# Attention with decomposed relative positions on one core: where the tiles of the row maximum stand in the order of a pair of heads

## The chip, the core and the metric

The kernel runs on one core of a Trainium2 chip. The metric is the device time of one execution in microseconds (us). TensorE (PE) does the matrix products, with its weight loads (PEld) overlapping them; VectorE (DVE), ScalarE (ACT) and GpSimd (POOL) do the elementwise work; SyncE (SP) issues most of the DMAs.

## The reference

The kernel computes one attention layer in the manner of a vision transformer, over 8 images of 32 x 32 positions and 768 channels, with 12 heads of 64:

```python
x_n = group_norm(x, 32 groups)
q, k, v = split(x_n @ qkv_w.T + qkv_b)                    # per image and head: 1024 x 64 each
rel_h = einsum('bnhwc,hkc->bnhwk', q, table_h)            # 32 offsets by row
rel_w = einsum('bnhwc,wkc->bnhwk', q, table_w)            # 32 offsets by column
scores = q @ k.T * 64 ** -0.5 + rel_h[..., :, None] + rel_w[..., None, :]
out = softmax(scores) @ v
y = x + out @ proj_w.T + proj_b
```

## The kernel before

There are three phases: the projection to q, k and v; the attention (`attend`); the projection of the output. The change is in the attention, which takes 48 **pairs** of heads one after another (`NIT`, 8 images of 6 pairs). The order of the work is written out by hand, once for each engine, and the engines meet in semaphores only.

**A pair on TensorE** is 8 **steps**, one for each block of 128 keys (`step`). A step of pair n holds, in this order: 8 score products in float32r (`score`, line 1103: for each of the two heads 4, two of them `ps_s<-q_pair,k_crossed` and two `ps_s<-q_biased,k_biased`, 512 queries each); 4 products of probabilities and values of the block before (`values`, line 1117: the profile counts 8, as each is two passes); and 4 products with few rows that begin the scores of the next block (`local_scores`, line 1085). The local ones run side by side, and one of them is where I count a step to begin.

**The row maximum.** The softmax subtracts an approximate row maximum, found ahead of the exponentials by a product of its own. For a pair that is 32 **tiles** of 128 queries by 512 keys (`max_tile`, line 1065). VectorE reduces each (`row_max`, line 907, `half_max<-aux`). The tiles go to two banks of PSUM, called t0 and t1 (`aux`), so that a tile waits for the reduction of the tile before it in its bank. When all 32 are reduced, `negate_max` takes the maximum of both halves (line 913), TensorE transposes it (`transpose_max`, line 1071, into bank 0), and VectorE negates it (line 918, `mx_t`). SP then copies `mx_t` to where the first scores of the next pair read it.

The tiles of pair n + 1 stand between the scores of pair n. The table `FILL` says where: it has an entry for each step, with (place, what) in it. Places 0 to 7 are ahead of the eight score products, place 8 is behind the last, ahead of the values, and **place 9 is behind the values, ahead of the local products**. What is t0 or t1 (a tile and its bank) or c0 to c3 (offsets of pair n + 2, two products each, line 1043). Step 5, for example, has a tile in the places 0, 2, 4, 6, 8 and 9; step 7 has none.

**The other engines in a pair.** ScalarE takes the exponential of each head's scores (`exp`, line 815, two in a step) and does the copies and roundings between them: `copy_q` behind step 5, `w_high` (line 755: w's rounding, which writes rows of `q_max` that the tiles read) of head 0 behind step 6 and of head 1 behind step 7. GpSimd adds the probabilities up (line 697, two sums in each of the steps 1 to 7, `prob_sum<-prob_sum,prob`, both inputs in SBUF). VectorE ends a pair with `negate_max(n + 1)` and `normalise(n - 1)` (line 932, `o<-raw,rec`, also with both inputs in SBUF).

The first tile of a pair waits for four semaphores: `max_in`, `q_max_copied`, `w_hi_done` and `max_t_done`. The last of these is what line 918 of the pair before signals.

Of the kernel before, what the change touches and what calls it, by code (L numbers as in the profile page):

```python
# [38 lines left out]
NIT = B * NPAIR  # L39
CB = C // P  # L40
KB = T // P
# [333 lines left out]
def attend(nc, qk_hi, qk_lo, v_pairs, rel_tables, one_hots, local_hots, identity, h_scratch, h_shifted, w_scratch, den_scratch,  # L375
# [17 lines left out]
    with ExitStack() as ctx:  # L393
# [75 lines left out]

        FILL = (((0, 't0'), (2, 't1'), (4, 't0'), (6, 't1'), (8, 't0'), (9, 't1')),
# [6 lines left out]
        PER_STEP = [sum(what[0] == "t" for _, what in fill) for fill in FILL]  # L479
        FIRST_TILE = [sum(PER_STEP[:kb]) for kb in range(KB + 1)]  # L480
        BANK = [int(what[1]) for fill in FILL for _, what in fill if what[0] == "t"]

        WP_AT = ((), (), (0, 1), (2, 3), (4,), (5,), (), ())
        FIRST_AT = ((), (), (), (), (0, 1), (2,), (3, 4), (5,))
        BEHIND_DEN = 9

        BEHIND_OFFS = {15: 3}
        BEFORE_OFFS = {0: 6, 1: None, 2: None, 3: None}
        MEMSETS = 3

        LOCAL_IN = 16 * 4
# [13 lines left out]
        def last_in_bank(bank, t):  # L505

            return max((i for i in range(t) if BANK[i] == bank), default=None)

# [4 lines left out]
        def before(n, end):  # L513

            return not isinstance(n, int) or n < end
# [185 lines left out]
        def scalar(act):  # L701
# [47 lines left out]
            def w_high(n, s, heads=(0, 1)):  # L749

                act.wait_ge(w_in, 32 * n + 16)
                if positive(n - 1):
                    act.wait_ge(tile_done, TILES * (n - 1))
                for e in heads:
                    nc.scalar.activation(by_row(q_max[s][w_rows, e, :]), w_raw[:, e], ACT.Identity).then_inc(w_hi_done, 1)
# [61 lines left out]
            def pair(n, i):  # L817
                s = i % 2
                more = before(n, NIT - 2)
                for kb in range(KB):  # L820
                    if kb == 2 and more:
                        copy_offs(n + 2, 1)
                    exp(n, kb, 0)
                    if kb == 1 and more:
                        copy_offs(n + 2, 0)
                    if kb == 3 and more:
                        copy_offs(n + 2, 3)
                    if kb == 5 and positive(n):
                        store_reciprocals(n - 1)
                    if kb == 6 and positive(n):  # L830
                        spread_reciprocals(n - 1)
                    exp(n, kb, 1)
                    if kb == 0 and before(n, NIT - 1):
                        copy_k(n + 1, 1 - s)
                    if kb == 0 and positive(n):
                        copy_output(n - 1)
                    if kb == 1 and positive(n):
                        copy_denominators(n - 1)
                        store_denominators(n - 1)
                    if kb == 2 and more:  # L840
                        copy_offs(n + 2, 2)
                    if kb == 2 and positive(n):
                        load_denominators(n - 1)
                    if kb == 3 and before(n, NIT - 1):
                        copy_k_crossed(n + 1, 1 - s)
                    if kb == 4 and more:
                        copy_q_max(n + 2, s, (i + 2) % 3)
                    if kb == 5 and before(n, NIT - 1):
                        copy_q(n + 1, 1 - s, (i + 1) % 3)
                    if kb == 6 and more:  # L850
                        w_high(n + 2, s, (0,))
                    if kb == 7 and more:
                        w_high(n + 2, s, (1,))
                    if n == NIT - 1:
                        for k in WP_AT[kb]:
                            copy_wp(k)
                        for k in FIRST_AT[kb]:
                            out_first.split_hi(act, k)
# [3 lines left out]
        def vector(dve):  # L862
# [86 lines left out]
                                     AX_X).then_inc(max_done, 2)  # L949
            dve.wait_ge(memsets, MEMSETS)  # L950
            negate_max(0)

            def pair(n, i):
                more = before(n, NIT - 2)
                last = isinstance(n, int) and n == NIT - 1

                t = 0

                def tiles(count):
                    nonlocal t  # L960
                    if before(n, NIT - 1):
                        for _ in range(count):
                            row_max(n + 1, t)
                            t += 1

                def low(e, half):
                    if before(n, NIT - 1):
                        w_low(n + 1, 1 - i % 2, e, half)

                def offs_rest(c):  # L970
                    if more:
                        h_low(n + 2, c)

                for kb in range(KB):
                    if kb == 0:
                        tiles(5)
                        low(0, 0)
                        tiles(1)
                    elif kb == 1:
                        tiles(2)  # L980
                        offs_rest(0)
                        tiles(1)
                        low(0, 1)
                        low(1, 0)
                    elif kb == 2:
                        tiles(1)
                        offs_rest(1)
                        tiles(1)
                        low(1, 1)
                        tiles(1)  # L990
                        offs_rest(2)
                    elif kb == 3:
                        tiles(2)
                        offs_rest(3)
                        tiles(1)
                    elif kb == 4:
                        tiles(5)
                        if positive(n):
                            invert_denominators(n - 1)
                        tiles(1)  # L1000
                    elif kb == 5:
                        tiles(6)
                    elif kb == 6:
                        tiles(5)
                    elif kb == 7:
                        pass
                    if last and kb > 0:
                        last_sum(kb)
                        for k in WP_AT[kb]:
                            split_wp(k)  # L1010
                        for k in FIRST_AT[kb]:
                            out_first.split_lo(dve, k)
                if before(n, NIT - 1):
                    negate_max(n + 1)
                if positive(n):
                    normalise(n - 1)
            pairs(dve, pair)
# [9 lines left out]
        def tensor(pe):  # L1027
# [138 lines left out]
            def step(n, i, kb):  # L1166

                s = i % 2
                t = FIRST_TILE[kb]
                more = before(n, NIT - 2)  # L1170

                def fill(place):
                    nonlocal t
                    for at, what in FILL[kb]:
                        if at == place and what[0] == "t" and before(n, NIT - 1):
                            max_tile(n + 1, 1 - s, t)
                            t += 1
                        if at == place and what[0] == "c" and more:
                            offsets(n + 2, int(what[1]), (i + 2) % 3)
                place = 0  # L1180
                for e in range(2):
                    for j in range(2):
                        for half in range(2):
                            fill(place)
                            score(n, i, e, kb, j, half)
                            place += 1
                fill(place)
                if kb > 0:
                    values(n, s, kb - 1)
                elif positive(n):  # L1190
                    values(n - 1, 1 - s, KB - 1)
                fill(9)
                if kb == 1 and positive(n):
                    denominators(n - 1)
                if kb == KB - 2 and before(n, NIT - 1):
                    transpose_max(n + 1)
                if kb < KB - 1:
                    local_scores(n, s, kb + 1)
                elif before(n, NIT - 1):
                    local_scores(n + 1, 1 - s, 0)  # L1200

            def pair(n, i):
                for kb in range(KB):
# [267 lines left out]
```

## Time and profile before

| what | us |
|---|---|
| median of 3 runs (lowest, highest) | 3945.17 (3943.79, 3946.03) |
| the profiled execution: its own time | 3944.56 |
| its span, from the first to the last instruction | 3942.8 |
| PE busy in the span | 3850.3 (98%) |
| DVE, ACT, POOL busy | 2029.7, 2032.7, 1635.9 |

The mean granted TensorE clock is 0.991 of full speed. Spans and starts in the rows below are of the profiled execution, in us from its first instruction.

### The profile page before, as it was taken

Reading aid. Unit: us, or ns where it says so; the run is one execution under the profiler, and the core shown is the slowest. Engines: PE = TensorE matmul, PEld = TensorE weight load, DVE = VectorE, ACT = ScalarE, POOL = GpSimd, SP = SyncE. Lnnn points to the kernel's source line nnn. Section 1 sums busy time; section 2 is a strip of 40 time slices with the busy share of each in tenths; the row PEclk is TensorE's granted clock in tenths of the full one; section 3 lists DMA queues with packets and bytes.
Section 4 is the critical chain, followed back from the end, with each engine's and each line's share of the span. In section 5 each row is a group of like instructions: output and inputs, shape, how many; then the busy total and the mean of one; then the engine's idle time right before and its main releaser. Section 6 shows DMA issues by size and latency. Waiting matters only on the chain.

```text
span 3942.8 us, 48309 instructions
## 1 busy us (share of the span) xinstructions
PE 3850.3 (98%) x17552; PEld 2550.6 (65%) x17552; DVE 2029.7 (51%) x2704; ACT 2032.7 (52%) x2004; POOL 1635.9 (41%) x675
## 2 busy tenths in 40 slices
PE   6999999999995999999999999999999999999999
PEld 5888888888884455555555555555555555548887
DVE  5222222222112666676666667666676666664332
ACT  3211211211213677777777777777777777751111
POOL 1000000000000577776777777776777777760000
PEclk9999999999997999999999999999999999999999
DMA  6243243243235666677767666677776766645554
GB/s 207 98 145 140 94 146 142 92 149 142 92 118 142 134 148 151 152 156 153 158 155 153 153 149 153 147 157 154 155 162 148 156 151 148 151 119 185 191 190 159
DMA packets 508712, 581.14 MB, mean 147 GB/s; under 512 B 290236, under 2 KB 342844, under 8 KB 502776
## 3 DMA queue, kind: packets, MB, share of 16 engines
q1 hardware_dynamic: 487104, 553.05, 54.3%
q10 hardware_dynamic: 21432, 25.81, 2.6%
q8 instruction: 102, 1.67, 0.2%
q14 instruction: 74, 0.61, 0.1%
HBM read 312.15 MB, written 277.59 MB: 150 GB/s over the span
## 4 chain that ended last, share of the span: by engine, by line
PE 63%; ACT 3%; DVE 1%; issue 1%; DMA 1%; SPq 0%; ACTq 0%; POOL 0%; DVEq 0%; POOLq 0%
PE ps_s L1103 18%; PE ps_o L1117 16%; PE aux L1065 11%; PE ps_y L1256 10%; PE ps_s L1085 4%; PE aux L1043 1%; ACT offs L715 1%; ACT prob L815 1%; PE aux L1136 1%; PE aux L1044 1%; PE aux L1071 0%; DVE half_max L948 0%; DVE prob_sum L894 0%; PE ps_s L1157 0%; DMA q_pair<-q_lo_d 0%
## 5 line engine op out<-in xcount | busy, mean ns | idle before, releaser
L697 POOL TENSOR_TENSOR prob_sum<-prob_sum,prob 128x1024 f32<-128x1024 f32 x570 | 1396.4, 2476 | 175.1 <-ACT prob L815 174.8
L907 DVE TENSOR_REDUCE half_max<-aux 128x1 f32<-128x512 f32 x1504 | 1037.1, 690 | 504.5 <-PE aux L1065 500.9
L815 ACT ACTIVATE prob<-ps_s 128x1024 f32<-128x1024 f32 x768 | 777.0, 1025 | 462.1 <-PE ps_s L1103 442.8
L1117 PE MATMUL ps_o<-prob,v 128*64 128x512 f32 x3072 | 743.6, 605 | 0.0
L1065 PE MATMUL aux<-shared 128*128 128x512 f32 x1504 | 654.0, 435 | 2.0 <-DVE half_max L907 1.9
L678 POOL MEMSET offs<- 128x128 f32 x1 | 0.2, 204 | 1198.2 <-POOLq L67 1198.2
L1065 PEld LDWEIGHTS aux<-shared 128*128 128x128 f32 x1504 | 281.1, 187 | 332.0 <-issue 247.4
L1103 PE MATMUL ps_s<-q_pair,k_crossed 128*128 128x512 f32 x1536 | 491.5, 401 | 0.0
L1103 PE MATMUL ps_s<-q_biased,k_biased 128*128 128x512 f32 x1536 | 479.9, 393 | 0.0
L347 PE MATMUL ps_qkv<-x_hi,w_hi 128*128 128x512 f32 x1152 | 450.0, 391 | 9.2 <-issue 9.2
L347 PE MATMUL ps_qkv<-x_hi,w_lo 128*128 128x512 f32 x1152 | 449.5, 390 | 0.0
L347 PE MATMUL ps_qkv<-x_lo,w_hi 128*128 128x512 f32 x1152 | 449.4, 390 | 0.0
L694 POOL TENSOR_TENSOR prob_sum<-prob 128x1024 f32<-128x1024 f32 x95 | 229.9, 2440 | 507.7 <-PE aux L1136 428.6
L206 ACT ACTIVATE out_slots<-ps_qkv,bias 128x512 fp32r<-128x512 f32 x192 | 132.1, 688 | 571.3 <-PE ps_qkv L347 571.3
L1117 PEld LDWEIGHTS ps_o<-prob,v 128*64 128x64 f32 x3072 | 186.3, 136 | 357.0 <-issue 350.9
L305 DVE SCALAR_TENSOR_TENSOR out_slots<-ps_qkv,bias,out_slots 128x512 fp32r<-128x512 f32 x192 | 142.9, 747 | 494.8 <-ACT out_slots L206 494.7
L1256 PE MATMUL ps_y<-o_hi,shared 128*128 128x512 f32 x1152 | 358.6, 392 | 4.4 <-DVE o_lo L1266 4.4
L1103 PEld LDWEIGHTS ps_s<-q_biased,k_biased 128*128 128x128 f32 x1536 | 288.9, 188 | 59.9
L1103 PEld LDWEIGHTS ps_s<-q_pair,k_crossed 128*128 128x128 f32 x1536 | 281.3, 188 | 70.3 <-issue 25.2
L357 PE MATMUL ps_qkv<-w_hi,x_hi 128*128 128x384 f32 x768 | 257.4, 335 | 1.4 <-DVE w_lo L242 1.4
L357 PE MATMUL ps_qkv<-w_hi,x_lo 128*128 128x384 f32 x768 | 256.8, 334 | 0.0
L357 PE MATMUL ps_qkv<-w_lo,x_hi 128*128 128x384 f32 x768 | 256.7, 334 | 0.0
(89 smaller groups left out, 4292.3 us busy)
## 6 DMA issues: line engine op xcount, KB each, us to landing
q_hi_d<-out_slots SPq DMA_DIRECT2D x96, 256.0 KB, 2.1
q_lo_d<-out_slots SPq DMA_DIRECT2D x96, 256.0 KB, 2.4
k_hi_d<-out_slots SPq DMA_DIRECT2D x96, 256.0 KB, 2.1
k_lo_d<-out_slots SPq DMA_DIRECT2D x96, 256.0 KB, 2.3
v_d<-out_slots SPq DMA_DIRECT2D x128, 192.0 KB, 2.1
q_pair<-q_hi_d SPq DMA_DIRECT2D x48, 512.0 KB, 5.0
q_pair<-q_lo_d SPq DMA_DIRECT2D x48, 512.0 KB, 6.7
shared<-k_hi_d SPq DMA_DIRECT2D x48, 512.0 KB, 12.0
```

The lines of the kernel that those rows point to most:

```text
L305: nc.vector.scalar_tensor_tensor(out_lo[:, s, :].bitcast(F32R), ps[:, g % BANKS, :], bias[:, g:g + 1], out_hi[:, s, :], ALU.add, ALU.subtr ...
L347: last_mm = nc.tensor.matmul(out, w[:, k, cols], x[:, h, k, :], start=(k == 0 and j == 0), stop=(k == CB - 1 and j == 2))
L357: last_mm = nc.tensor.matmul(out, x[:, h, k, toks], w[:, k, cols], start=(k == 0 and j == 0), stop=(k == CB - 1 and j == 2))
L694: nc.gpsimd.tensor_tensor(prob_sum[:, e, :], prob[:, e, 0, :], prob[:, e, 1, :], ALU.add).then_inc(sums[e], 1)
L697: nc.gpsimd.tensor_tensor(prob_sum[:, e, :], prob_sum[:, e, :], prob[:, e, kb % SLOTS, :], ALU.add).then_inc(sums[e], 1)
L815: nc.scalar.activation(prob[:, e, kb % SLOTS, :], ps_s[:, e, :], ACT.Exp).then_inc(exp_done, 1)
L907: nc.vector.reduce_max(half_max[:, t:t + 1], aux[:, BANK[t] * HALF:(BANK[t] + 1) * HALF], AX_X).then_inc(max_done, 1)
L1065: mm = nc.tensor.matmul(aux[:, bank], q_max[s][:, e, qb * P:(qb + 1) * P], k_max[s][:, e, half * HALF:(half + 1) * HALF], start=True, stop ...
L1085: nc.tensor.matmul(ps_s[:, g // 2, g % 2 * HALF:(g % 2 + 1) * HALF], k_local[rows, keys], q_local[s][rows, NVAR - 1 - kb // 2, :], start=T ...
L1103: mm = nc.tensor.matmul(ps_s[:, e, cols], k[:, e, keys], q[:, e, cols], start=False, stop=(j == 1))
L1117: mm = nc.tensor.matmul(ps_o[own[e], cols], v[s][:, kb, own[e]], prob[:, e, kb % SLOTS, cols], start=(kb == 0), stop=(kb == KB - 1))
L1256: mm = nc.tensor.matmul(ps[:, g, :], w[:, k, cols], o[h][:, k, :], start=(k == 0 and j == 0), stop=(k == CB - 1 and j == 2))
```

## The change

Four of the 32 tiles of a pair move into step 7 of the pair ahead. The tiles of pair n + 2 now begin in step 7 of pair n, in the places 0, 4, 6 and 8. Steps 0, 4 and 5 give up the tile in place 9, step 6 gives up the one in place 8. Steps 1, 2 and 3 keep theirs. What the tiles' numbers set (which tile waits for the denominators, for the offsets) is shifted to the same places. The banks alternate the other way in steps 0 and 5. On ScalarE `w_high` of head 0 and `copy_q` change places. On VectorE `negate_max` stands right behind the reductions of step 6, then come the four reductions of step 7, and `normalise` behind them. Ahead of the first pair four tiles are issued in a row.

```diff
         FILL = (...
-                ((0, 't0'), (2, 't1'), (4, 't0'), (6, 't1'), (8, 't0')), ())
+                ((0, 't0'), (2, 't1'), (4, 't0'), (6, 't1')),
+                ((0, 't1'), (4, 't0'), (6, 't1'), (8, 't0')))
...
-        FIRST_TILE = [sum(PER_STEP[:kb]) for kb in range(KB + 1)]
-        BANK = [int(what[1]) for fill in FILL for _, what in fill if what[0] == "t"]
+        FIRST_TILE = [PER_STEP[KB - 1] + sum(PER_STEP[:kb]) for kb in range(KB + 1)]
+        AHEAD = PER_STEP[KB - 1]
+        BANK = [int(what[1]) for fill in FILL[KB - 1:] + FILL[:KB - 1] for _, what in fill if what[0] == "t"]
...
-        BEHIND_DEN = 9
-        BEHIND_OFFS = {15: 3}
-        BEFORE_OFFS = {0: 6, 1: None, 2: None, 3: None}
+        BEHIND_DEN = 12
+        BEHIND_OFFS = {18: 3}
+        BEFORE_OFFS = {0: 9, 1: None, 2: None, 3: None}
...
-                    if kb == 5 and before(n, NIT - 1):
+                    if kb == 5 and more:
+                        w_high(n + 2, s, (0,))
+                    if kb == 6 and before(n, NIT - 1):
                         copy_q(n + 1, 1 - s, (i + 1) % 3)
-                    if kb == 6 and more:
-                        w_high(n + 2, s, (0,))
...
             negate_max(0)
+            for t in range(AHEAD):
+                row_max(1, t)
...
-                t = 0
+                t = AHEAD
...
+                def tiles_ahead():
+                    if more:
+                        for t in range(AHEAD):
+                            row_max(n + 2, t)
...
                     elif kb == 4:
-                        tiles(5)
+                        tiles(4)
                         if positive(n):
                             invert_denominators(n - 1)
                         tiles(1)
                     elif kb == 5:
-                        tiles(6)
-                    elif kb == 6:
                         tiles(5)
+                    elif kb == 6:
+                        tiles(4)
+                        if before(n, NIT - 1):
+                            negate_max(n + 1)
                     elif kb == 7:
-                        pass
+                        tiles_ahead()
...
-                if before(n, NIT - 1):
-                    negate_max(n + 1)
                 if positive(n):
                     normalise(n - 1)
...
-                t = FIRST_TILE[kb]
+                t = FIRST_TILE[kb] if kb < KB - 1 else 0
...
-                        if at == place and what[0] == "t" and before(n, NIT - 1):
-                            max_tile(n + 1, 1 - s, t)
+                        if at == place and what[0] == "t" and before(n, NIT - 1 - (kb == KB - 1)):
+                            max_tile(n + 1 + (kb == KB - 1), s if kb == KB - 1 else 1 - s, t)
...
+            for t in range(AHEAD):
+                max_tile(1, 1, t)
```

In the order of the changed kernel line numbers are 2 higher on VectorE and 8 higher on TensorE: 1073 are the tiles, 1079 the transpose, 1093 the local products, 1111 the scores, 1125 the values.

TensorE, from the transpose at the end of step 6 to the first tile of step 0, before:

```order
L1071 MATMUL aux<-ident,mx 128x128 [waits max_ready]
L1085 MATMUL ps_s<-q_local,k_local 128x512 [waits exp_done]
L1085 MATMUL ps_s<-q_local,k_local 128x512 x3
L1103 MATMUL ps_s<-q_pair,k_crossed 128x512 x2
L1103 MATMUL ps_s<-q_biased,k_biased 128x512 x2
L1103 MATMUL ps_s<-q_pair,k_crossed 128x512 x2
L1103 MATMUL ps_s<-q_biased,k_biased 128x512 x2
L1117 MATMUL ps_o<-prob,v 64x512 [waits exp_done]
L1117 MATMUL ps_o<-prob,v 64x512 x3
L1085 MATMUL ps_s<-q_local,k_local 128x512 [waits exp_done,max_first_in,local_in]
L1085 MATMUL ps_s<-q_local,k_local 128x512 x3
L1065 MATMUL aux<-shared 128x512 [waits w_hi_done2,max_t_done,q_max_copied,max_in]
```

and in the changed kernel, from the same transpose to the values of step 7:

```order
L1079 MATMUL aux<-ident,mx 128x128 [waits max_ready]
L1093 MATMUL ps_s<-q_local,k_local 128x512 [waits exp_done]
L1093 MATMUL ps_s<-q_local,k_local 128x512 x3
L1073 MATMUL aux<-shared 128x512 [waits w_hi_done2,max_t_done,q_max_copied,max_in]
L1111 MATMUL ps_s<-q_pair,k_crossed 128x512 x2
L1111 MATMUL ps_s<-q_biased,k_biased 128x512 x2
L1073 MATMUL aux<-shared 128x512
L1111 MATMUL ps_s<-q_pair,k_crossed 128x512 x2
L1073 MATMUL aux<-shared 128x512 [waits max_done]
L1111 MATMUL ps_s<-q_biased,k_biased 128x512 x2
L1073 MATMUL aux<-shared 128x512 [waits max_done]
L1125 MATMUL ps_o<-prob,v 64x512 [waits exp_done]
```

The tile with the four waits stood a whole step behind the transpose; now only the four local products stand between them.

VectorE, from the reductions of step 5 to those of step 0 of the next pair, before:

```order
L907 TENSOR_REDUCE half_max<-aux 128x1 [waits tile_done] x12
L913 TENSOR_REDUCE mx<-half_max 128x16 [waits max_t_ps,max_done]
L918 TENSOR_SCALAR mx_t<-aux 16x128 [waits max_rest_in,max_first_in,max_t_ps]
L932 TENSOR_TENSOR o<-raw,rec 128x1024 [waits o_stored,raw_out,rec_in]
L907 TENSOR_REDUCE half_max<-aux 128x1 [waits max_ready,tile_done]
L907 TENSOR_REDUCE half_max<-aux 128x1 [waits tile_done] x4
L883 TENSOR_TENSOR q_biased<-offs_low,shared 32x512 [waits s_done,w_hi_done2]
```

and in the changed kernel:

```order
L909 TENSOR_REDUCE half_max<-aux 128x1 [waits tile_done] x10
L915 TENSOR_REDUCE mx<-half_max 128x16 [waits max_t_ps,max_done]
L920 TENSOR_SCALAR mx_t<-aux 16x128 [waits max_rest_in,max_first_in,max_t_ps]
L909 TENSOR_REDUCE half_max<-aux 128x1 [waits max_ready,tile_done]
L909 TENSOR_REDUCE half_max<-aux 128x1 [waits tile_done] x3
L934 TENSOR_TENSOR o<-raw,rec 128x1024 [waits o_stored,raw_out,rec_in]
L909 TENSOR_REDUCE half_max<-aux 128x1 [waits tile_done] x5
L885 TENSOR_TENSOR q_biased<-offs_low,shared 32x512 [waits s_done,w_hi_done2]
```

`normalise` (932, now 934) has moved behind four reductions and stands right ahead of the five of step 0.

## Rows read from the trace of the kernel before

**Rows 1.** 1400 to 3480 us: busy PE, PEld, DVE, ACT, POOL; clock, DMA share, GB/s

```profile
1400.00:3480.00 2080.00, 2076.68 (x9289) 1078.33 (x9289) 1441.21 (x1954) 1575.66 (x1418) 1517.07 (x623) 1.00 0.70 152
```

**Rows 2.** PE's waits over the whole span: total, times, longest

```profile
PE aux L1065 <- DVE half_max L907: 1.9, 2, 1.6
```

**Rows 3.** Timeline of PE, end of step 4 to the next pair: start, us, what

```profile
2031.38 0.50 PE L1065 MATMUL aux<-shared 128*128 128x512 f32 x1
2031.81 0.51 PE L1085 MATMUL ps_s<-q_local,k_local 17*128 17x512 f32 x4
...
2035.48 1.94 PE L1117 MATMUL ps_o<-prob,v 128*64 128x512 f32 x8
2037.34 0.50 PE L1065 MATMUL aux<-shared 128*128 128x512 f32 x1
2037.78 0.51 PE L1085 MATMUL ps_s<-q_local,k_local 17*128 17x512 f32 x4
...
2039.72 0.39 PE L1065 MATMUL aux<-shared 128*128 128x512 f32 x1
...
2043.28 0.33 PE L1071 MATMUL aux<-ident,mx 128*128 128x128 f32 x1
2043.54 0.51 PE L1085 MATMUL ps_s<-q_local,k_local 17*128 17x512 f32 x4
...
2046.05 1.94 PE L1117 MATMUL ps_o<-prob,v 128*64 128x512 f32 x8
2047.91 0.51 PE L1085 MATMUL ps_s<-q_local,k_local 17*128 17x512 f32 x4
2048.35 0.50 PE L1065 MATMUL aux<-shared 128*128 128x512 f32 x1
```

**Rows 4.** Timeline of DVE at the end of that pair and into the next

```profile
2043.65 0.28 DVE L918 TENSOR_SCALAR mx_t<-aux 16x128 fp32r<-16x128 f32 x1 [1.22 <-PE aux L1071]
2044.46 2.35 DVE L932 TENSOR_TENSOR o<-raw,rec 128x1024 f32<-128x1024 f32 x1 [0.54 <-DMA rec<-rec_d]
...
2048.89 3.46 DVE L907 TENSOR_REDUCE half_max<-aux 128x1 f32<-128x512 f32 x5 [2.07 <-PE aux L1065]
```

**Rows 5.** DVE, the instruction before two waits of PE end

```profile
1293.34 0.19 DVE L913 TENSOR_REDUCE mx<-half_max 128x16 f32<-128x32 f32 x1
...
2021.32 0.69 DVE L907 TENSOR_REDUCE half_max<-aux 128x1 f32<-128x512 f32 x1
```

**Rows 6.** PE's weight loads behind those two

```profile
1293.64 0.18 PEld L1071 LDWEIGHTS aux<-ident,mx 128*128 128x128 f32 x1 [2.46 <-issue]
...
2022.06 0.19 PEld L1065 LDWEIGHTS aux<-shared 128*128 128x128 f32 x1 [0.29 <-DVE half_max L907]
2022.16 0.19 PEld L1043 LDWEIGHTS aux<-q_pair,table_hi 128*128 128x128 f32 x1
```

**Rows 7.** Timeline of POOL: step 2, then steps 6 and 7

```profile
2018.50 5.42 POOL L697 TENSOR_TENSOR prob_sum<-prob_sum,prob 128x1024 f32<-128x1024 f32 x2
...
2041.02 4.72 POOL L697 TENSOR_TENSOR prob_sum<-prob_sum,prob 128x1024 f32<-128x1024 f32 x2 [1.26 <-ACT prob L815]
2046.33 5.08 POOL L697 TENSOR_TENSOR prob_sum<-prob_sum,prob 128x1024 f32<-128x1024 f32 x2 [0.60 <-ACT prob L815]
```

**Rows 8.** Timeline of DVE, an instruction of step 2

```profile
2017.44 1.92 DVE L883 TENSOR_TENSOR q_biased<-offs_low,shared 32x512 fp32r<-32x512 f32 x1
```

**Rows 9.** Timeline of ACT: the two exponentials of step 7

```profile
2045.23 1.95 ACT L815 ACTIVATE prob<-ps_s 128x1024 f32<-128x1024 f32 x2 [0.88 <-PE ps_s L1103]
```

**Rows 10.** Timeline of PE at the first pair's first step, its first score products

```profile
1297.70 1.05 PE L1103 MATMUL ps_s<-q_pair,k_crossed 128*128 128x512 f32 x2
```

**Rows 11.** Timeline of DVE there

```profile
1297.94 0.69 DVE L907 TENSOR_REDUCE half_max<-aux 128x1 f32<-128x512 f32 x1 [3.51 <-PE aux L1065]
```

**Rows 12.** SP's issue of w's offsets, and the DMA's median us to landing

```profile
2031.15 0.33 SPq L568 DMA_DIRECT2D offs_low<-w_d  x1
...
offs_low<-w_d SPq DMA_DIRECT2D x44, 256.0 KB, 3.4
```

More of the change, by code:

```diff
@@ L467, in attend @@
         TILES = 2 * 2 * KB
-        FILL = (((0, 't0'), (2, 't1'), (4, 't0'), (6, 't1'), (8, 't0'), (9, 't1')),
+        FILL = (((0, 't1'), (2, 't0'), (4, 't1'), (6, 't0'), (8, 't1')),
                 ((0, 't0'), (2, 't1'), (4, 'c0'), (6, 't1')),
@@ L977, in pair @@
                         low(0, 0)
-                        tiles(1)
                     elif kb == 1:
@@ L1001, in pair @@
                     elif kb == 5:
-                        tiles(6)
+                        tiles(5)
                     elif kb == 6:
-                        tiles(5)
+                        tiles(4)
+                        if before(n, NIT - 1):
+                            negate_max(n + 1)
                     elif kb == 7:
-                        pass
+                        tiles_ahead()
                     if last and kb > 0:
```

4 rows, old and new, of the table FILL are left out of this document.

## The prediction

> **What bounds the kernel now.** I read the busy time of the attention stretch first. TensorE is busy for 2076.68 of 2080 us at full clock, while VectorE is busy for 1441, ScalarE for 1576 and GpSimd for 1517 [rows 1]. So TensorE bounds a pair, and the other engines count only where TensorE waits for them. The list of PE's waits says that it hardly does: over the whole span the tiles waited 1.9 us for their reductions [rows 2]. A busy PE doesn't mean that each slot costs the same, though, so I read the timeline of one pair next and measured what a tile costs in each place. These starts are what the whole forecast rests on [rows 3].
>
> **A tile in place 9 costs more than one elsewhere.** With a tile there the values of step 5 start at 2035.48, the tile at 2037.34 (1.86 later) and the local products at 2037.78 (0.44 later). The one ahead of step 5 takes 0.43 (2031.38 to 2031.81). In step 7 there is none, and the local products follow the values after the same 1.86 (2046.05 to 2047.91). So such a tile costs its whole 0.43 to 0.44; I take 0.43 [rows 3].
>
> Elsewhere: step 6 has five tiles (places 0 to 8) and the transpose and takes 5.76 (2037.78 to 2043.54). The transpose takes 0.26 (2043.28 to 2043.54). Step 7, with nothing, takes 4.37. That leaves 1.13 for five tiles, 0.23 each [rows 3]. Between score products a tile's weight load and start are hidden; behind the values they are not.
>
> **The saving.** A pair gives up three tiles in place 9 (steps 0, 4, 5: 3 x 0.43 = 1.29) and one in place 8 (0.23), and takes on four in step 7 in the places 0, 4, 6, 8 (4 x 0.23 = 0.92). That is 0.60 a pair. 46 pairs have a pair two behind them: 46 x 0.60 = **27.6 us**. The 47th gives up its four and takes on none: **1.5 us** more.
>
> **First wait added: the first tile waits for mx_t (step 7, place 0).** I count from the start of step 7 (2043.54). mx_t is ready at 2043.65 + 0.28 = 2043.93 [rows 4], 0.39 into the step; the first slot behind the local products is at 0.44 (2047.91 to 2048.35 in the next step [rows 3]). How long a weight load starts behind the VectorE instruction that it waits for, two places show: 1293.34 + 0.19 to 1293.64, 0.11, where several semaphores were waited for, and 2021.32 + 0.69 to 2022.06, 0.05, where it was one [rows 5, 6]. This tile waits for four, so I take 0.11: it starts at 0.50 instead of 0.44. Cost 0.06, bounds 0 and 0.2 (each further wait might cost another 0.05): 46 x 0.06 = **2.8 us**. Behind it on PE stand the scores of step 7, which have slack to nobody: PE is the bound.
>
> **Second wait added: the reductions of step 0 behind normalise.** This is the one to follow in detail. Step 7 now lasts 4.37 + 0.92 + 0.06 = 5.35. Its last tile (place 8) starts some 0.33 ahead of the values, at 3.16; it is there after 0.4 (0.39 [rows 3]), and the reduction takes 0.69 [rows 5], so normalise can start at about 4.3. Before, it started at 0.92 (2044.46) and was over 1.1 ahead of the next pair [rows 4].
>
> How long does it take? It started at 2044.46 while GpSimd was in its sums, which ended at 2041.02 + 4.72 = 2045.74, and it ended at 2046.81, 1.07 behind them. The next two sums, which start at 2046.33 in the records, took 5.08 instead of 4.72: 0.36 more [rows 4, 7]. So the two engines don't share, they take turns. In the new place the sum that is running is the first of step 7. The first exponential started 1.69 into step 7 (2045.23) [rows 9]; with a tile (0.23) and the wait (0.06) ahead of it, at 1.98. It takes 0.98 (1.95 for two), the sum starts 0.07 behind, at 3.03, and takes 2.36 (4.72 for two [rows 7]): it ends at 5.4. Normalise ends 1.07 behind, at **6.5**. The first reduction of step 0 ends at 7.2.
>
> Who needs it? The tile in place 4 of step 0, whose bank it frees. Place 4 is 1.94 behind a step's start (2037.78 to 2039.72 [rows 3]), so at 5.35 + 1.94 = 7.29. A load starts 0.05 behind the reduction and takes another 0.11 until the next load can go (2022.06 to 2022.16 [rows 6]), when it isn't hidden: 7.2 + 0.16 = 7.36 to 7.4. Cost about 0.1. The tiles behind come every 0.69 and the reductions take 0.69 (3.46 for five [rows 4]), so nothing is lost twice. 45 x 0.1 = **4.5 us** (the first pair has no normalise ahead of it). Bounds: 0, and 0.35 if normalise ends a quarter of a us later than I work out.
>
> The Trainium skill has the rule for this (SBUF — State Buffer, "Who interferes with whom"): a VectorE instruction with two SBUF inputs and a GpSimd instruction that reads SBUF take the shared port as an exclusive lock, whoever issues first holds it for its whole instruction, and a tensor_reduce on VectorE never contends. By that rule, and the trace agrees (normalise ended 1.07 behind the end of the sum), normalise ends at 6.5; were one to take the 2.35 of its row as a fixed length, it would end at 6.65 and the wait would be 0.25, 11 us in all.
>
> **The start.** Ahead of the first pair there are now four tiles in a row and a fifth in place 0, two banks, so they go at the pace of the reductions. The first of these ends at 1297.94 + 0.69 = 1298.63 [rows 11], the second at 1299.3, the third at 1300.2 (its tile starts at 1298.7, takes about 0.7 at the clock of that time, and 0.69 for the reduction). The fifth tile starts then, and the first scores 0.6 behind it, at 1300.85 instead of 1297.70 [rows 10]. That is 3.15, less 0.43 for that step's tile in place 9: **2.7 us** once. TensorE's clock is still low there (two score products took 1.05 [rows 10]); if it rises later for the gaps, 2 us more.
>
> **What costs nothing.** w_high of head 0 comes a step sooner, behind step 5, so w's offsets must have landed: SP issues that load at 2031.15, it lands 3.4 later at 2034.55 [rows 12], and ScalarE comes to w_high behind the second exponential of step 5, which can't start before the scores end, just ahead of the values at 2035.48 [rows 3], and takes 0.98: 2036.4, or 2036.0 with step 4 0.43 shorter. So 1.4 us is left. Without it ScalarE would wait, and its next exponential with it. copy_q behind step 6 is needed a step later. Steps 0, 4 and 5 shrink to about 5.5; the two sums of GpSimd take 4.72 and two exponentials and a copy of ScalarE about 4, so both still fit. SP's copy of mx_t has step 7's extra 0.98 to land. The DMA share of 0.70 [rows 1] leaves room.
>
> **Sum.** -27.6 - 1.5 + 2.8 + 4.5 + 2.7 = -19.1 us. Against the profiled execution's own 3944.56 that is 3925.5; the median of the runs is 0.6 above that execution, so about **3926 us**, 0.5% faster.
>
> **The rivals.**
>
> *The waits don't show (14%).* The load behind local products is never hidden anyway, and normalise could be done in time. Then both waits are 0: 3945.2 - 26.4 = 3918.8. For it: PE's slots before had 0.05 to 0.1 to spare. Against it: mx_t's 0.39 + 0.11 is past 0.44 in every pair.
>
> *The waits eat most of it (12%).* If normalise ends 0.3 later, or the four semaphores cost 0.2, the two waits are 0.4 to 0.5 a pair instead of 0.16: 3937 to 3943. For it: the margin in step 0 is already negative, so each further delay counts in full. Against it: every duration in the chain is a steady one.
>
> *Normalise is locked out by both sums (6%): slower.* The two sums of step 7 stand back to back, and in the new place normalise comes while the first runs. If the second got ahead of it, normalise would end at 5.4 + 2.36 + 1.07 = 8.8, the first reduction at 9.5, and the tile in place 4 would start 2.4 late instead of 0.1: 45 x 2.3 = 103 us more, 4030 us. It decides from an end of 7.1 on, where the waits are the 0.60 saved. Against it: in step 2 a VectorE instruction with two SBUF inputs started at 2017.44, sums running back to back; it ended at 2019.36, and the two sums from 2018.50 on took 5.42 instead of 4.72: it got in between [rows 7, 8]. By the Trainium skill's rule of who issues first (the page and section above) normalise goes ahead too, as it waits before the second sum is issued, and no wait of 2.3 comes about.
>
> *The forecast (68%):* 3920 to 3935.
>
> **How the numbers follow.** About 0.2% (8 us) is what a measurement of this kernel can tell from no change. Faster by more than that: the forecast, the first rival, and a little of the second: 0.83. Within it: most of the second: 0.11. Slower: the third: 0.06. The range for 8 in 10 takes in the first rival's time and ends where the second begins: 3917 to 3937.
>
> **What the new profile would show.** Right: values to local products 1.86 in steps 0, 4, 5; steps 4 and 5 at about 5.5, step 7 at 5.35, a pair 0.44 shorter than before; the first tile of step 7 starting 0.5 into it; normalise from 4.3 to 6.5; the tile in place 4 of step 0 late by 0.1. Wrong: normalise ending past 6.8; PE waits for reductions in step 7; ScalarE waiting for w's offsets behind step 5; the first pair more than 5 us longer.

## The result, and the profile after

| | before | changed |
|---|---|---|
| median (lowest, highest), us | 3945.39 (3943.79, 3946.03), 4 runs | 3926.39 (3923.93, 3927.77), 4 runs |
| span of the profiled execution | 3942.8 | 3923.4 |

The ratio is 0.995, with a 95% interval of 0.9938 to 0.9962: 19.0 us or 0.5% faster. The forecast was 3926.0.

The stretch that answers to [rows 1] looks the same: TensorE is full, the others are not. The time isn't in such a view.

```profile
1400.00:3480.00 2080.00, 2075.27 (x9386) 1086.70 (x9384) 1436.95 (x1966) 1597.25 (x1429) 1564.00 (x630) 1.00 0.70 153
```

It is in the starts of the steps. A step's length is the time from its first local product to that of the next step. The table gives it in us, as a mean over 43 pairs (the 3rd to the 45th). The kernels of the experiments below are in the same table.

| kernel, step: | 0 | 1 | 2 | 3 | 4 | 5 | 6 | 7 | pair |
|---|---|---|---|---|---|---|---|---|---|
| before | 5.95 | 6.51 | 6.37 | 5.97 | 5.95 | 5.94 | 5.77 | 4.35 | 46.81 |
| changed | 5.53 | 6.51 | 6.37 | 6.03 | 5.51 | 5.51 | 5.53 | 5.34 | 46.33 |
| both orders of waits | 5.52 | 6.50 | 6.38 | 5.96 | 5.51 | 5.51 | 5.54 | 5.28 | 46.21 |
| and a fifth tile ahead | 5.52 | 6.50 | 5.95 | 5.97 | 5.52 | 5.51 | 5.54 | 5.51 | 46.02 |
| and no place 9 in step 3 | 5.52 | 6.50 | 5.95 | 5.40 | 5.51 | 5.51 | 5.77 | 5.53 | 45.69 |
| and place 8 for place 6 | 5.52 | 6.50 | 5.95 | 5.26 | 5.51 | 5.52 | 5.77 | 5.53 | 45.55 |
| changed, spare reduction behind normalise | 5.71 | 6.49 | 6.38 | 6.03 | 5.52 | 5.51 | 5.54 | 5.34 | 46.52 |

Steps 0, 4 and 5 lost 0.42 to 0.44, step 6 lost 0.24, step 7 gained 0.99; step 3 gained 0.06, which I had not forecast. Over the 45 pairs from the second to the 46th that is 21.6 us. The first pair is 2.5 longer, the 47th 1.4 shorter. Ahead of the first pair 0.5 was saved and behind the last 1.6 lost, in work that is the same in both kernels. Together: 19.4 of span.

The chain that the forecast worked out, in the changed kernel. TensorE, from the transpose of step 6 to place 4 of step 0 (answers to [rows 3]):

```profile
2036.89 0.33 PE L1079 MATMUL aux<-ident,mx 128*128 128x128 f32 x1
2037.15 0.51 PE L1093 MATMUL ps_s<-q_local,k_local 17*128 17x512 f32 x4
2037.68 0.47 PE L1073 MATMUL aux<-shared 128*128 128x512 f32 x1
...
2040.62 1.94 PE L1125 MATMUL ps_o<-prob,v 128*64 128x512 f32 x8
2042.49 0.51 PE L1093 MATMUL ps_s<-q_local,k_local 17*128 17x512 f32 x4
2042.93 0.50 PE L1073 MATMUL aux<-shared 128*128 128x512 f32 x1
...
2044.42 0.41 PE L1073 MATMUL aux<-shared 128*128 128x512 f32 x1
```

the weight load of its first tile:

```profile
2037.65 0.19 PEld L1073 LDWEIGHTS aux<-shared 128*128 128x128 f32 x1 [0.31 <-issue]
```

VectorE (answers to [rows 4]):

```profile
2037.26 0.28 DVE L920 TENSOR_SCALAR mx_t<-aux 16x128 fp32r<-16x128 f32 x1 [1.68 <-PE aux L1079]
2038.19 0.69 DVE L909 TENSOR_REDUCE half_max<-aux 128x1 f32<-128x512 f32 x1 [0.65 <-PE aux L1073]
2039.34 2.08 DVE L909 TENSOR_REDUCE half_max<-aux 128x1 f32<-128x512 f32 x3 [0.46 <-PE aux L1073]
2041.34 2.33 DVE L934 TENSOR_TENSOR o<-raw,rec 128x1024 f32<-128x1024 f32 x1
2043.59 3.35 DVE L909 TENSOR_REDUCE half_max<-aux 128x1 f32<-128x512 f32 x5
```

and GpSimd (answers to [rows 7]):

```profile
2034.86 4.72 POOL L699 TENSOR_TENSOR prob_sum<-prob_sum,prob 128x1024 f32<-128x1024 f32 x2 [0.77 <-ACT prob L817]
2040.21 5.72 POOL L699 TENSOR_TENSOR prob_sum<-prob_sum,prob 128x1024 f32<-128x1024 f32 x2 [0.64 <-ACT prob L817]
```

Step 7 starts at 2037.15. `mx_t` is there 0.39 into it (2037.26 + 0.28 = 2037.54), and the tile's load starts at 0.50. Normalise starts at 4.19 and ends at 6.52. The sums of step 7 start at 3.06. They take 5.72 instead of 4.72, the 1.0 for which normalise holds up the second. So far this is the forecast (0.50, 4.3, 6.5). Then comes place 4 of step 0: the tile starts 1.93 behind the step's start (2042.49 to 2044.42), as it did before (1.94). The forecast had it 0.1 late.

That tile's weight load did wait for the first reduction behind normalise, which ends at 2044.27, but it came just in time:

```profile
2043.59 0.68 DVE L909 TENSOR_REDUCE half_max<-aux 128x1 f32<-128x512 f32 x1
2044.32 0.19 PEld L1073 LDWEIGHTS aux<-shared 128*128 128x128 f32 x1 [0.18 <-DVE half_max L909]
```

### The profile page after: what moved, and what is told of

The parts are those of the page before. It is cut to its first block, busy times and chain, and to the rows that moved or that the text cites. A ratio compares the mean times of both kernels' runs of the same rounds, so it can differ in the third digit from the quotient of the medians.

```text
span 3923.4 us, 48309 instructions
## 1 busy us (share of the span) xinstructions
PE 3828.3 (98%) x17552; PEld 2549.3 (65%) x17552; DVE 2014.7 (51%) x2704; ACT 2043.5 (52%) x2004; POOL 1665.0 (42%) x675
## 4 chain that ended last, share of the span: by engine, by line
PE 63%; ACT 3%; DVE 1%; issue 1%; DMA 1%; SPq 0%; ACTq 0%; POOL 0%; DVEq 0%; POOLq 0%
PE ps_s L1111 18%; PE ps_o L1125 16%; PE aux L1073 11%; PE ps_y L1267 10%; PE ps_s L1093 4%; PE aux L1051 1%; ACT offs L717 1%; ACT prob L817 1%; PE aux L1144 1%; PE aux L1052 1%; PE aux L1079 0%; DVE half_max L950 0%; DVE prob_sum L896 0%; PE ps_s L1165 0%; DMA q_pair<-q_lo_d 0%
## 5 line engine op out<-in xcount | busy, mean ns | idle before, releaser
L699 POOL TENSOR_TENSOR prob_sum<-prob_sum,prob 128x1024 f32<-128x1024 f32 x570 | 1425.6, 2527 | 138.9 <-ACT prob L817 138.6
L1073 PE MATMUL aux<-shared 128*128 128x512 f32 x1504 | 640.6, 426 | 3.4 <-DVE half_max L909 2.2
```

The costliest lines, as they stand in the source:

```text
L699: nc.gpsimd.tensor_tensor(prob_sum[:, e, :], prob_sum[:, e, :], prob[:, e, kb % SLOTS, :], ALU.add).then_inc(sums[e], 1)
L1073: mm = nc.tensor.matmul(aux[:, bank], q_max[s][:, e, qb * P:(qb + 1) * P], k_max[s][:, e, half * HALF:(half + 1) * HALF], start=True, stop ...
```

## The experiments

Each is the changed kernel with the edit shown; the fourth, the seventh and the eighth each keep edits of the ones ahead of them, as their texts say. The times are medians. The intervals (95%) are of the ratio to the kernel before.

**1 and 2. The order of a tile's waits.** Step 3's extra 0.06 is at the tile in its place 6. In the changed kernel this tile starts 0.56 behind the two score products ahead of it (2062.61 to 2063.17), whose usual length is 0.46:

```profile
2062.61 0.62 PE L1111 MATMUL ps_s<-q_pair,k_crossed 128*128 128x512 f32 x2
2063.17 0.47 PE L1073 MATMUL aux<-shared 128*128 128x512 f32 x1
2063.48 0.39 PE L1051 MATMUL aux<-q_pair,table_hi 128*128 128x512 f32 x1
```

With the renumbering it is tile 16, the one that also asks for `w_hi_done`. In the trace one semaphore of several is asked for by the weight load itself, the one that the code names first; the others are waited for by an instruction of their own ahead of it, which takes 0.051 us. For tile 16 that instruction is on line 1066, the wait for `max_done`:

```profile
L1066 PEldq EVENT_SEMAPHORE  x47: 51/51/51, 1321.8 to 3452.1; - x47
```

The late semaphore, `max_done`, was named second.

```diff
                     pe.wait_ge(q_max_copied, n + 1)
-                if t % (2 * KB) == 0:
                     pe.wait_ge(w_hi_done, 2 * n + e + 1)
-                if t == 0:
                     pe.wait_ge(max_t_done, n)
                 behind = last_in_bank(BANK[t], t)
                 if behind is not None:
                     pe.wait_ge(max_done, TILES * n + behind + 1)
+                if t == 2 * KB:
+                    pe.wait_ge(w_hi_done, 2 * n + e + 1)
```

> The changed kernel, with one edit: the tile 16 of a pair (now in step 3, place 6) asks for max_done first and for w_hi_done second, instead of the other way round. Theory A (how many semaphores stand ahead of a weight load, and which of them is the late one, is what costs): the score product ahead of that tile is followed after 0.25 us as before the change instead of 0.35, the step gets 0.06 shorter (6.03 to 5.97), a pair 46.33 to 46.27, the whole 3926.4 - 2.8 = 3923.6. Theory B (the reduction it waits for ends later than before the change): nothing moves, a pair stays 46.33.

Measured: 3923.44 (0.9932 to 0.9965). Step 3 is 5.97, the tile starts 0.49 behind:

```profile
2015.50 0.63 PE L1111 MATMUL ps_s<-q_pair,k_crossed 128*128 128x512 f32 x2
2015.99 0.50 PE L1073 MATMUL aux<-shared 128*128 128x512 f32 x1
2016.33 0.39 PE L1051 MATMUL aux<-q_pair,table_hi 128*128 128x512 f32 x1
```

The second kernel does the same for `max_t_done` of tile 0.

```diff
                 if t == 0:
+                    pe.wait_ge(max_t_done, n)
                     pe.wait_ge(max_in, MAX_IN * (n + 1))
                     pe.wait_ge(q_max_copied, n + 1)
 ...
-                if t == 0:
-                    pe.wait_ge(max_t_done, n)
```

> The changed kernel, with one edit: the first tile of a pair asks for max_t_done first of its four semaphores. Theory A: the weight load starts 0.44 behind the local products instead of 0.50, step 7 gets 0.06 shorter (5.34 to 5.28), a pair 46.33 to 46.27, the whole 3923.6. Theory B (mx_t is itself too late): step 7 stays 5.34.

Measured: 3922.48 (0.9928 to 0.9961); step 7 is 5.27 instead of 5.34. The local products start at 2036.89 and `mx_t` is there 0.39 later. The tile now follows at 0.45 (it was 0.53), its load at 0.44, 0.05 behind `mx_t`:

```profile
2036.89 0.50 PE L1092 MATMUL ps_s<-q_local,k_local 17*128 17x512 f32 x4
2037.34 0.50 PE L1072 MATMUL aux<-shared 128*128 128x512 f32 x1
```

```profile
2037.33 0.19 PEld L1072 LDWEIGHTS aux<-shared 128*128 128x128 f32 x1 [0.25 <-DVE mx_t L920]
```

```profile
2037.00 0.28 DVE L920 TENSOR_SCALAR mx_t<-aux 16x128 fp32r<-16x128 f32 x1 [1.68 <-PE aux L1078]
```

Both bear theory A out by the steps. The medians alone (3 and 4 us, with a spread of 3 to 4 us between runs) would not have.

**3. Both edits together.**

> Both edits of the two kernels ahead of it together. Theory A: they add up, a pair 46.33 to 46.21, the whole 3926.4 - 5.6 = 3921. Rival: with step 7 shorter by 0.06, normalise is late for place 4 of step 0 and that step gives the 0.06 back: a pair 46.27, 3923.6.

Measured: 3919.41 (0.9921 to 0.9954), a pair 46.21. The two gains add up, and step 0 gave nothing back (5.52).

**4. A fifth tile ahead.** With both orders of waits kept, the tile in place 9 of step 2 stands in place 2 of step 7. The banks of step 0 alternate the other way for it, VectorE takes the moved reduction in step 7 instead of step 2, and the numbers 12 and 9 of the two tests become 13 and 10. The main lines:

```diff
-                ((0, 'c1'), (2, 't1'), (6, 't1'), (8, 'c2'), (9, 't1')),
+                ((0, 'c1'), (2, 't1'), (6, 't1'), (8, 'c2')),
 ...
-                ((0, 't1'), (4, 't0'), (6, 't1'), (8, 't0')))
+                ((0, 't1'), (2, 't0'), (4, 't1'), (6, 't0'), (8, 't1')))
```

> Both orders of waits, and a fifth tile moved ahead: step 7 gets a tile in each of the places 0, 2, 4, 6, 8 and step 2 gives up the one in place 9. Theory A (a tile in place 9 costs 0.43, elsewhere 0.23, and normalise waits for the sum of GpSimd anyway, so that a fifth reduction ahead of it costs nothing): a pair 46.21 - 0.20 = 46.01, the whole 3921 - 9 = 3912. Rival: normalise ends later by the fifth reduction and place 4 of step 0 waits: 0.1 to 0.3 a pair back, 3917 to 3926.

Measured: 3910.13 (0.9898 to 0.9931), a pair 46.02. The fifth reduction was free, as normalise still starts before the first sum of step 7 is over (2034.57 + 2.38 = 2036.95) and step 0 is still 5.52:

```profile
2032.31 3.47 DVE L909 TENSOR_REDUCE half_max<-aux 128x1 f32<-128x512 f32 x5 [0.59 <-PE aux L1072]
2035.70 2.33 DVE L934 TENSOR_TENSOR o<-raw,rec 128x1024 f32<-128x1024 f32 x1
```

```profile
2034.57 2.38 POOL L699 TENSOR_TENSOR prob_sum<-prob_sum,prob 128x1024 f32<-128x1024 f32 x1 [0.85 <-ACT prob L817]
```

**5. ScalarE's part undone.**

```diff
-                    if kb == 5 and more:
-                        w_high(n + 2, s, (0,))
-                    if kb == 6 and before(n, NIT - 1):
+                    if kb == 5 and before(n, NIT - 1):
                         copy_q(n + 1, 1 - s, (i + 1) % 3)
+                    if kb == 6 and more:
+                        w_high(n + 2, s, (0,))
```

> The changed kernel with ScalarE's part undone: copy_q behind step 5 and w_high of head 0 behind step 6, as before. Theory A (the first tile in step 7 needs it): w_high starts behind the second exponential of step 6 (0.95 before step 7 begins), takes 2.0 and ends 1.05 into step 7; the tile's weight load starts at 1.15 instead of 0.50. 0.65 x 46 = 30 us, 3956, slower than before the change. Rival (ScalarE's order only costs nothing either way): 3926.

Measured: 3962.13 (1.0028 to 1.0061), slower than before. Step 7 is 6.09. The load starts 1.26 into it (a mean), 0.1 later than expected. PE's waits from 1400 to 3480 us:

```profile
PE aux L1073 <- ACT shared L757: 34.6, 44, 1.4
```

So the gain hangs on the place of `w_high`, w's rounding, on ScalarE: with it back behind step 6, the moved tiles make the kernel slower.

**6. Normalise ahead of the reductions of step 7.**

```diff
                     elif kb == 7:
+                        if positive(n):
+                            normalise(n - 1)
                         tiles_ahead()
 ...
-                if positive(n):
-                    normalise(n - 1)
```

> The changed kernel with VectorE's normalise ahead of the four reductions of step 7 instead of behind them. Theory A (normalise waits for the sum of GpSimd that is running, whole, then takes 1.07 more): it waits for the second sum of step 6, which ends 2.4 into step 7, and ends at 3.5; the first reduction ends at 4.1, and the tile in place 6 waits for it: 4.3 instead of 2.5. 1.8 x 45 = 80 us, 4007, slower than before the change. Rival (normalise takes its 1.2 whatever GpSimd does): it ends at 1.9, the first reduction at 2.6, the tile in place 6 waits 0.3, 13 us, 3940.

Measured: 4007.54 (1.0140 to 1.0174); step 7 is 7.14. VectorE, GpSimd and TensorE in a step 7 that starts at 2062.98:

```profile
2064.12 2.32 DVE L934 TENSOR_TENSOR o<-raw,rec 128x1024 f32<-128x1024 f32 x1 [0.75 <-DMA rec<-rec_d]
2066.36 2.67 DVE L909 TENSOR_REDUCE half_max<-aux 128x1 f32<-128x512 f32 x4
```

```profile
2060.66 4.70 POOL L699 TENSOR_TENSOR prob_sum<-prob_sum,prob 128x1024 f32<-128x1024 f32 x2 [0.79 <-ACT prob L817]
```

```profile
2064.73 0.39 PE L1073 MATMUL aux<-shared 128*128 128x512 f32 x1
2067.10 0.50 PE L1073 MATMUL aux<-shared 128*128 128x512 f32 x1 [1.51 <-DVE half_max L909]
```

The sums of step 6 end at 2065.36 and normalise 1.08 behind them. The tile in place 6 then waits 1.51 for the reduction behind it.

**7. The last tile in place 9.** On top of the kernel of experiment 4 the tile in place 9 of step 3 goes to place 8 of step 6. In step 3 the local products wait for the second exponential, in the changed kernel for example:

```profile
2066.93 0.19 PEld L1093 LDWEIGHTS ps_s<-q_local,k_local 17*128 17x128 f32 x4 [0.38 <-ACT prob L817]
```

Their load starts 0.57 behind that of the tile ahead of it (at 2066.36), not 0.43 as elsewhere. Without the tile they would only wait longer. So on ScalarE the copies of the offsets c3 go behind that exponential. The new banks of the steps 4 to 7 and the order of VectorE, which follows them, are left out here:

```diff
-                ((2, 't1'), (6, 't1'), (6, 'c3'), (9, 't1')),
+                ((2, 't1'), (6, 't1'), (6, 'c3')),
 ...
-                    if kb == 3 and more:
-                        copy_offs(n + 2, 3)
                     ...
                     exp(n, kb, 1)
 ...
+                    if kb == 3 and more:
+                        copy_offs(n + 2, 3)
                     if kb == 3 and before(n, NIT - 1):
                         copy_k_crossed(n + 1, 1 - s)
```

> The kernel with both orders of waits and five tiles ahead, and on top of it: the last tile in place 9, that of step 3, moves to place 8 of step 6 (step 4 to 7 change their banks for it), and on ScalarE the copies of the offsets c3 come behind the second exponential of step 3, not ahead of it. Theory A (in step 3 the local products wait for that exponential, so both edits are needed together): step 3 goes from 5.97 to 5.40 and step 6 from 5.54 to 5.77, a pair from 46.01 to 45.67, the whole 3910 - 15.6 = 3894.5. Rival: ScalarE is now late elsewhere (the copy of k behind it delays the exponentials of step 4, or w's offsets land later than the end of step 5), and 0.1 to 0.5 a pair comes back.

Measured: 3894.74 (0.9856 to 0.9889), a pair 45.69. Step 3 is 5.40 and step 6 is 5.77, as theory A had them. The 0.57 of step 3 would be 0.43 for the tile and 0.14 for the wait, but the two edits were not run apart, so this split is not shown.

**8. Place 8 for place 6**, on top of experiment 7.

```diff
-                ((0, 'c1'), (2, 't1'), (6, 't1'), (8, 'c2')),
-                ((2, 't1'), (6, 't1'), (6, 'c3')),
+                ((0, 'c1'), (2, 't1'), (8, 't1'), (8, 'c2')),
+                ((2, 't1'), (6, 'c3'), (8, 't1')),
```

> The same as the kernel ahead of it, and in the steps 2 and 3 the tile in place 6 stands in place 8. Theory A (in place 6 those two start behind the reduction of place 2, which VectorE does late, and their weight load isn't hidden; in place 8 it has long been done): 0.13 less in each of the two steps, a pair from 45.67 to 45.41, the whole 3894.5 - 12 = 3882.5. Rival: the reductions get later by the same and VectorE's roundings of step 2 with them, so that the next tile or offset waits instead: no change.

Measured: 3888.37 (0.9841 to 0.9874). Step 3 lost 0.14, step 2 nothing. In step 2 the offsets c2 stand right behind the tile, and they wait for VectorE's rounding of c1, which ends at 2000.79; their load starts 0.12 behind it:

```profile
2000.11 0.68 DVE L875 TENSOR_TENSOR offs_low<-aux,offs 64x512 fp32r<-64x512 f32 x1
```

```profile
2000.91 0.19 PEld L1049 LDWEIGHTS aux<-q_pair,table_hi 128*128 128x128 f32 x1 [0.38 <-issue]
```

Theory A held in one step and the rival in the other. This is the fastest version: 1.4% below the kernel before, against 0.5% for the change as it was made.

**9 and 10. Is there a margin at place 4 of step 0?** One spare reduction, behind normalise (experiment 9, as shown) or ahead of it (experiment 10, the same line above `normalise`):

```diff
                 if positive(n):
                     normalise(n - 1)
+                if positive(n):
+                    nc.vector.reduce_max(spare[:, :], words(k_local[:, 0:P]), AX_X)
```

> The changed kernel with one spare reduction on VectorE (128 x 128 numbers of k_local into a column nobody reads, about 0.2 to 0.29 us long, reckoned between 0.19 for 32 numbers and 0.69 for 512) behind normalise, ahead of the reductions of step 0. Theory A (the wait at place 4 of step 0 that I forecast isn't seen because the first reduction behind normalise takes 0.60 instead of 0.69, which leaves a margin of just nothing): it shows at once, step 0 goes from 5.53 to 5.7 or 5.8, 45 x 0.2 to 0.29 = 9 to 13 us, 3935 to 3939. Rival (place 4 has a margin of some tenths): 3926.

Measured: 3933.13 (0.9958 to 0.9982; one of the seven executions took 12310 us, which hardly moves the median and which nothing here explains). Step 0 went from 5.53 to 5.71. The spare reduction pushed the others by 0.19:

```profile
2043.94 2.33 DVE L935 TENSOR_TENSOR o<-raw,rec 128x1024 f32<-128x1024 f32 x1
2046.20 0.27 DVE L1027 TENSOR_REDUCE spare<-k_local 128x1 f32<-128x128 f32 x1
2046.39 3.34 DVE L910 TENSOR_REDUCE half_max<-aux 128x1 f32<-128x512 f32 x5
```

> The same spare reduction, but ahead of normalise, behind the four reductions of step 7. Theory A (normalise ends 1.07 behind the sum of GpSimd, whenever it starts before that sum's end): it starts 0.2 to 0.3 later, at 4.45, well ahead of 5.43, and ends at 6.51 as without: no change, 3926. Rival (normalise's length is its own, 2.33): it ends 0.2 to 0.3 later and the run is as slow as with the spare reduction behind it, 3935 to 3939.

Measured: 3925.91 (0.9936 to 0.9969), no change. Normalise starts 0.19 later (2040.69 instead of 2040.50, where the spare reduction now starts) and is that much shorter. It ends 1.08 behind the first sum of step 7, as before:

```profile
2040.50 0.28 DVE L1025 TENSOR_REDUCE spare<-k_local 128x1 f32<-128x128 f32 x1
2040.69 2.14 DVE L935 TENSOR_TENSOR o<-raw,rec 128x1024 f32<-128x1024 f32 x1
```

```profile
2039.37 2.37 POOL L700 TENSOR_TENSOR prob_sum<-prob_sum,prob 128x1024 f32<-128x1024 f32 x1 [0.64 <-ACT prob L818]
```

So of 0.19 added behind normalise 0.18 reaches the step, and of 0.19 ahead of it nothing. The margin at place 4 is about 0.01.

## Why the prediction held, and where it missed

*The price of a tile by its place.* Right. Steps 4 and 5 lost 0.44 and 0.43, step 6 0.24. Experiment 4 moved one more tile at the same prices (step 2 lost 0.43, step 7 gained 0.23), and in experiment 7 the tile cost step 6 the same 0.23.

*The first wait, 0.06.* Right in its size, wrong in its reason. The load started at 0.50, and step 7 was 0.06 to 0.07 shorter once the order of the waits was changed. I had taken 0.11 from one row and put it down to the number of semaphores. Experiment 2 shows that it is the order: with four semaphores still there, it is 0.05 when the late one is named first.

*The second wait, 0.1 a pair or 4.5 us.* Missed in its size: it was 0 (place 4 at 1.93, step 0 at 5.53). The place and the mechanism were right: normalise ended at 6.5, and experiment 9 shows that a push of 0.19 shows in the step. What I mis-sized is the first reduction behind it. I took 0.69; it ended 0.60 behind normalise. In the records it starts some 0.08 before normalise is over (2043.59 and 2043.67) and takes 0.68. That put the tile's bank free at 7.11 + 0.16 = 7.27, just at its slot, 5.34 + 1.93. The forecast's rounding took part in the miss: its own terms, not rounded on the way (3.03 + 2.36 + 1.07 + 0.69 + 0.16), come to 7.31 against a slot of 7.29, a wait of 0.02, and even 7.36 is 0.07 late and not 0.1. That 6.46 was rounded up to 6.5, where normalise did end (6.52), was luck.

*What costs nothing.* Missed in one place: 0.06 a pair, 2.8 us, in step 3. I had written that the numbering is shifted to the same places. The tiles 12 and 18 are; tile 16, where the second head begins, is not in the list of those numbers, and it moved to a place that waits for its reduction (experiment 1). This is a term that the forecast put at nothing without listing the tests on a tile's number. For ScalarE, GpSimd and the DMAs the cover held: from 1400 to 3480 us the changed kernel's TensorE shows no wait.

*The start.* The first scores were forecast 3.15 late and were 3.17 late, counted from the local products ahead of them: 4.49 in the changed kernel (the first two rows), 1.32 before (1296.38 to 1297.70, the third row and [rows 10]).

```profile
1295.88 0.80 PE L1093 MATMUL ps_s<-q_local,k_local 17*128 17x512 f32 x4 [2.25 <-DMA q_local<-mx_t]
1300.37 1.05 PE L1111 MATMUL ps_s<-q_pair,k_crossed 128*128 128x512 f32 x2
...
1296.38 0.80 PE L1085 MATMUL ps_s<-q_local,k_local 17*128 17x512 f32 x4 [2.26 <-DMA q_local<-mx_t]
```

But the forecast then took off 0.43 for step 0's tile in place 9, which its 46 x 0.60 had counted already. For the whole first pair it comes to 2.7 - 0.60 + 0.06 = 2.2 longer, and 2.5 was measured. (Its third reduction, 1298.7 + 0.7 + 0.69, is at 1300.1 and not 1300.2.) The granted clock also stayed low for longer, as the forecast feared: its mean from 1299 to 1302 us was 0.50, before it was 0.71. What that cost is not shown apart.

The two large misses are 4.5 too dear and 2.8 too cheap, and they cancel in part; most of the rest is the 1.1 us lost outside the pairs, in work that nobody changed. That the total came out within 0.4 us is so far luck: with the second wait alone put right the forecast is 3921.5, with step 3 alone 3928.8.

*The rivals.* "The waits don't show" was half true: one did, one didn't. "The waits eat most of it" is out: it wanted 0.4 to 0.5 a pair, and the two in question cost 0.06. The slow rival, normalise locked out by both sums, is out: the sums of step 7 stood back to back and normalise got in between, ending 1.08 behind the first. In experiment 6 it again ended 1.08 behind the sum that was running, where no second one stood behind it. This agrees with the Trainium skill (SBUF — State Buffer, "Who interferes with whom"): the port that the two share is an exclusive lock, and who comes second waits. Experiment 10 is the plainest sight of it: normalise started later and ended at the same time behind the sum.

## What to carry to other kernels

Where an engine is full, ask what one instruction costs in each place it could stand: read it as the difference between two stretches with and without it. Here the same tile cost 0.43 behind the values and 0.23 between scores, and the prices of the moved tiles followed from that. When work is renumbered, list every test on the number, also those that the change doesn't touch. And of several semaphores ahead of a weight load, name the one that is late first; both places tried here gained by it.

## What the runs showed that I had not expected

The order in which the waits of one weight load are written is worth 0.06 us each time that it stands on the critical path: 3919.41 against 3926.39 for two such places, some 90 times in all.

Normalise, a VectorE instruction with two SBUF inputs, has no length of its own beside GpSimd's sums: it took 2.33, 2.14 and 2.32 in the rows above, each time ending about 1.08 behind the sum that was running. Work ahead of it on VectorE was free where it ended before that sum did (experiments 4 and 10).
